# First layer's low part as a scan over threes, whole product on GpSimd, two waits on ScalarE, biases over three slots

### Which function is being tuned?

```python
# layer 0; xW = x @ Wx + b
a = xw_t + prev_h @ Wh
i, f, o = sigmoid(a[:, :H]), sigmoid(a[:, H:2*H]), sigmoid(a[:, 2*H:3*H])
g = tanh(a[:, 3*H:])
next_c = f * prev_c + i * g
next_h = o * tanh(next_c)
...
# layer 1 on x + hs of layer 0
fused = sigmoid(concatenate([x_t, h], -1) @ w_W + w_b)
hidden_state, output_state = split(fused, 2, axis=-1)
memory_state = x_t @ wx_W + wx_b + hidden_state * (h @ wh_W + wh_b)
h_new = output_state * h + (1 - output_state) * tanh(memory_state)
# result: (x + hs0) + hs1
```

### What does the change do?

The high part is written into a tile of threes (-64, 0, high), and ScalarE writes sigmoid(o) and tanh(c) into places 2 and 1 of threes whose place 0 is zero. One scan of VectorE over the 48 elements then leaves 64 o tanh(c) minus the high part, the low part, in every third place. VectorE's whole product is gone; GpSimd makes it once for each chunk, after h0_ready. Two waits that VectorE had at the first and second slot of a chunk stand on ScalarE, both at the first slot. TensorE reads h0 out of the tile of threes, and the four bias matmuls and some of the inputs are in other slots.

```diff
@@ ScalarE, slot
+                if tt == 0 and c >= 2 and t < STEPS:
+                    act.wait_ge(h0_whole, c - 1)
+                if tt == 0 and u // CH >= 2:
+                    act.wait_ge(out_ready, u // CH - 1)
...
-                    act.activation(o_gate[:, :], z_o[:, :], ACT.Sigmoid, scale=1 / ACC)
+                    act.activation(out_threes[:, t % RING, :, 2], z_o[:, :], ACT.Sigmoid, scale=1 / ACC)
                     act.wait_ge(cell_ready, t + 1)
-                    act.activation(t_cell[:, :], cell_of(t + 1), ACT.Tanh).then_inc(cell_tanh, 1)
+                    act.activation(out_threes[:, t % RING, :, 1], cell_of(t + 1), ACT.Tanh).then_inc(cell_tanh, 1)
@@ VectorE, slot
-                if l0 and tt == 0 and c >= 2:
-                    dve.wait_ge(x1_sum, c - 1)
-                if u > 0 and (u - 1) % CH == 0 and (u - 1) // CH >= 2:
-                    dve.wait_ge(out_ready, (u - 1) // CH - 1)
...
-                    V.scalar_tensor_tensor(out=h_part(h0_parts, 0), in0=halves(o_gate[:, :]), scalar=VS,
-                                           in1=halves(t_cell[:, :]), op0=ALU.mult, op1=ALU.mult)
-                    V.tensor_tensor(h0_all[:, i0, :], o_gate[:, :], t_cell[:, :], ALU.mult).then_inc(h0_whole, 1)
+                    V.scalar_tensor_tensor(out=h0_threes[:, 0, :, :, 2].rearrange("p k b -> p (k b)"),
+                                           in0=out_threes[:, i0, :, 2], scalar=VS, in1=out_threes[:, i0, :, 1],
+                                           op0=ALU.mult, op1=ALU.mult).then_inc(h0_high, 1)
...
-                    dve.wait_ge(h0_whole, t + 1)
-                    V.scalar_tensor_tensor(out=h_part(h0_parts, 1), in0=halves(h0_all[:, i0, :]), scalar=VS,
-                                           in1=h_part(h0_parts, 0), op0=ALU.mult, op1=ALU.subtract).then_inc(h0_ready, 1)
+                    dve.wait_ge(h0_high, t + 1)
+                    V.tensor_tensor_scan(out=h0_threes[:, 1].rearrange("p k b n -> p (k b n)"),
+                                         data0=out_threes[:, i0].rearrange("p s n -> p (s n)"),
+                                         data1=h0_threes[:, 0].rearrange("p k b n -> p (k b n)"), initial=0.0,
+                                         op0=ALU.mult, op1=ALU.subtract).then_inc(h0_ready, 1)
@@ GpSimd, once for each chunk
-                    pool.wait_ge(h0_whole, c * CH)
-                    pool.tensor_tensor(chunk(c - 1), h0_all[:, (c - 1) % 2 * CH:(c - 1) % 2 * CH + CH].rearrange("p t s -> p (t s)"),
-                                       chunk(c - 1), ALU.add).then_inc(x1_sum, 1)
+                    pool.wait_ge(h0_ready, c * CH)
+                    of = out_threes[:, (c - 1) % 2 * CH:(c - 1) % 2 * CH + CH].rearrange("p t s n -> p (t s) n")
+                    pool.tensor_tensor(h0_all[:, :], of[:, :, 1], of[:, :, 2], ALU.mult).then_inc(h0_whole, 1)
+                    pool.wait_ge(h0_whole, c)
+                    pool.tensor_tensor(chunk(c - 1), h0_all[:, :], chunk(c - 1), ALU.add).then_inc(x1_sum, 1)
@@ TensorE
+            def h0_of(k):
+                parts = h0_threes[:, :, k, :, 2].rearrange("p q b -> p b q")
+                return parts.unsqueeze(1).to_broadcast([P, 2, B, PART])
...
-                if tt == 0 and (more or have_x1):
-                    biases_in(other)
-                if tt == 1:
-                    first_inputs(4, 16)
-                if tt == 2:
-                    first_inputs(20, 32)
-                if tt == 3:
-                    second_inputs(4, 16)
+                if more or have_x1:
+                    if tt == 0:
+                        biases_in(other, 0)
+                        first_inputs(0, 4)
+                        biases_in(other, 3)
+                    if tt == 1:
+                        first_inputs(8, 12)
+                        biases_in(other, 1)
+                        first_inputs(12, 16)
+                    if tt == 2:
+                        first_inputs(20, 24)
+                        biases_in(other, 2)
+                        first_inputs(24, 28)
+                    if tt == 3:
+                        first_inputs(28, 32)
+                        second_inputs(4, 12)
...
                 if tt == 0:
-                    first_inputs(0, 4)
+                    first_inputs(4, 8)
...
                 if tt == 3:
-                    second_inputs(16, M1 * PER)
+                    second_inputs(12, M1 * PER)
```

More of the change, by code:

```diff
@@ L63, in recurrent_layers @@
         x1_parts = sb("x1_parts", [P, 2, K, CH, B, PART], F16)
-        h0_parts = sb("h0_parts", [P, K, B, PART], F16)
+        h0_threes = sb("h0_threes", [P, PART, K, B, 3], F16)
+        out_threes = sb("out_threes", [P, RING, S, 3])
         h1_parts = sb("h1_parts", [P, K, B, PART], F16)
-        h0_all = sb("h0_all", [P, RING, S])
+        h0_all = sb("h0_all", [P, CHUNK])
         h1_all = sb("h1_all", [P, RING, S, 2])
@@ L75, in recurrent_layers @@
         i_gate = sb("i_gate", [P, S])
-        o_gate = sb("o_gate", [P, S])
         cell_pairs = [sb(f"cell_pairs{i}", [P, 2 * S + 2]) for i in range(2)]
         f_pairs = sb("f_pairs", [P, 2 * S])
-        t_cell = sb("t_cell", [P, S])
         hid_fours = sb("hid_fours", [P, 4 * S])
@@ L126, in recurrent_layers @@
         cell_terms, cell_ready, cell_tanh = sem("cell_terms"), sem("cell_ready"), sem("cell_tanh")
-        h0_whole, h0_ready = sem("h0_whole"), sem("h0_ready")
+        h0_high, h0_ready, h0_whole = sem("h0_high"), sem("h0_ready"), sem("h0_whole")
+        threes_set = sem("threes_set")
         hid_summed, out_summed = sem("hid_summed"), sem("out_summed")
@@ L194, in _ @@
             pool.memset(keep_pairs[:, :], 0.0)
+            pool.memset(out_threes[:, :, :, 0], 0.0)
             for n, factor in enumerate((0.0, 1.0, 0.0, 1.0)):
@@ L310, in _ @@
             c3 = halves(cond[:, :])
-            V.tensor_scalar_mul(h_part(h0_parts, 0), c3, VS)
+            V.memset(h0_threes[:, :, :, :, 0], -VS)
+            V.memset(h0_threes[:, :, :, :, 1], 0.0).then_inc(threes_set, 1)
+            V.tensor_scalar_mul(h0_threes[:, 0, :, :, 2], c3, VS)
             V.tensor_scalar_mul(h_part(h1_parts, 0), c3, VS)
@@ L317, in _ @@
             dve.wait_ge(state_hi, 1)
-            for h in (h0_parts, h1_parts):
-                V.scalar_tensor_tensor(out=h_part(h, 1), in0=c3, scalar=VS, in1=h_part(h, 0),
-                                       op0=ALU.mult, op1=ALU.subtract).then_inc(state_ready, 1)
+            dve.wait_ge(threes_set, 1)
+            V.scalar_tensor_tensor(out=h0_threes[:, 1, :, :, 2], in0=c3, scalar=VS, in1=h0_threes[:, 0, :, :, 2],
+                                   op0=ALU.mult, op1=ALU.subtract).then_inc(state_ready, 1)
+            V.scalar_tensor_tensor(out=h_part(h1_parts, 1), in0=c3, scalar=VS, in1=h_part(h1_parts, 0),
+                                   op0=ALU.mult, op1=ALU.subtract).then_inc(state_ready, 1)
             dve.wait_ge(bias_split, 1)
@@ L413, in tile, with biases_in @@
                 return wparts[n][:, q, k, m * P:(m + 1) * P]
[L415 to L418, removed]
+            def biases_in(par, n):
+                banks, first, count = BANKS[n]
+                mm(banks[par][:, 0:count * SECTION].rearrange("p (n q) -> p n q", q=PART)[:, :, 0], bias_rows[:, :],
+                   chosen[:, first * SPAN:(first + count) * SPAN], start=True)
             def first_layer(par):
@@ L442, in with_spare, with h1_of @@
                 return bass.AP(sums.tensor, sums.offset, [step[0], [SPARE - sums.offset % 512, 2]] + step[1:])
+            def h0_of(k):
+                parts = h0_threes[:, :, k, :, 2].rearrange("p q b -> p b q")
+                return parts.unsqueeze(1).to_broadcast([P, 2, B, PART])
+            def h1_of(k):
+                return h1_parts[:, k].unsqueeze(1).to_broadcast([P, 2, B, PART])
             def recurrent(sums, tiles, matrix, h):
@@ L448, in recurrent @@
                             ins = mm(with_spare(sums[:, j]), tile(matrix, q, k, m),
-                                     h[:, k].unsqueeze(1).to_broadcast([P, 2, B, PART]))
+                                     h(k))
                 return ins
@@ L453, in _ @@
             pe.wait_ge(bias_ready, 1)
-            biases_in(0)
+            for n in range(len(BANKS)):
+                biases_in(0, n)
             pe.wait_ge(lo_ready, 1)
@@ L483, in slot @@
                         pe.wait_ge(h0_ready, t)
-                    recurrent(s_i[p0][:, tt], I, "wh0", h0_parts).then_inc(i_summed, 1)
+                    recurrent(s_i[p0][:, tt], I, "wh0", h0_of).then_inc(i_summed, 1)
                     if u > 0:
                         pe.wait_ge(z_hid_ready, u)
-                    recurrent(s_g[p0][:, tt], G, "wh0", h0_parts).then_inc(g_summed, 1)
+                    recurrent(s_g[p0][:, tt], G, "wh0", h0_of).then_inc(g_summed, 1)
                     if u > 0:
                         pe.wait_ge(z_out_ready, u)
```

(22 more changed lines are left out.)

### Where does the old version spend its time?

One profiled execution on the slowest core, in us unless ns is written; L12 is line 12 of the kernel. 1 busy time (PEld: TensorE's weight loads), 2 busy tenths in 40 slices (PEclk: granted clock), 3 DMA queues, 4 the chain that ended last, 5 costly groups with the idle time before them and its releaser, 6 DMA issues.

```text
span 1281.1 us, 86943 instructions
## 1 busy us (share of the span) xinstructions
PE 1139.2 (89%) x36360; PEld 1032.8 (81%) x36360; DVE 1121.4 (88%) x8208; ACT 884.1 (69%) x4102; POOL 312.5 (24%) x1074
## 2 busy tenths in 40 slices
PE   4899999999999999999999999999999999999995
PEld 3788888888888888888888888888888888888884
DVE  5888888888888888888888888888888888888886
ACT  4677777777777777777777777767777776777774
POOL 3122222222221222221222221222222222212211
PEclk8999999999999999999999999999999999999997
DMA  6000000000000000000000000000000000000000
GB/s 248 4 8 8 9 4 9 8 8 9 8 4 9 8 9 9 4 8 8 9 8 8 5 8 8 9 8 9 4 9 9 8 8 9 4 8 9 8 9 6
DMA packets 6072, 17.64 MB, mean 14 GB/s; under 512 B 784, under 2 KB 4912, under 8 KB 5296
## 3 DMA queue, kind: packets, MB, share of 16 engines
q1 hardware_dynamic: 5680, 12.09, 2.5%
HBM read 7.89 MB, written 4.19 MB: 9 GB/s over the span
## 4 chain that ended last, share of the span: by engine, by line
PE 63%; DVE 31%; issue 4%; ACT 1%; DMA 0%; DVEq 0%; POOLq 0%; POOL 0%; ACTq 0%
PE b_g_hid L410 24%; PE b_i L410 17%; PE b_o_mem L410 12%; PE b_f_out L410 10%; DVE z_hid L301 8%; DVE h_parts L383 6%; DVE h_parts L391 5%; DVE z_out L301 4%; DVE h_all L385 3%; DVE h_parts L339 1%; DVE h_parts L335 1%; DVE z_i L301 1%; DVE h_all L329 0%; DMA stage<-wx 0%; DVE wx_parts L296 0%
## 5 line engine op out<-in xcount | busy, mean ns | idle before, releaser
L410 PE MATMUL b_g_hid<-h_parts,wh_parts 128*128 128x32 f16 x8192 | 367.0, 177 | 18.8 <-DVE h_parts L339 18.5
L410 PE MATMUL b_o_mem<-h_parts,wh_parts 128*128 128x32 f16 x8192 | 360.0, 176 | 0.0
L410 PE MATMUL b_f_out<-h_parts,wh_parts 128*128 128x32 f16 x8192 | 360.0, 176 | 0.0
L410 PEld LDWEIGHTS b_g_hid<-h_parts,wh_parts 128*128 128x128 f16 x8192 | 274.8, 96 | 58.9 <-DVE h_parts L339 41.0
L410 PE MATMUL b_i<-h_parts,wh_parts 128*128 128x32 f16 x4096 | 187.6, 178 | 107.2 <-DVE h_parts L391 90.4
L410 PEld LDWEIGHTS b_o_mem<-h_parts,wh_parts 128*128 128x128 f16 x8192 | 277.4, 96 | 0.0
L410 PEld LDWEIGHTS b_f_out<-h_parts,wh_parts 128*128 128x128 f16 x8192 | 277.4, 96 | 0.0
L410 PEld LDWEIGHTS b_i<-h_parts,wh_parts 128*128 128x128 f16 x4096 | 136.4, 96 | 167.9 <-DVE h_parts L391 167.9
L241 POOL TENSOR_TENSOR xs<-h_all,xs 128x64 f32<-128x64 f32 x128 | 40.8, 319 | 912.3 <-DVE h_all L385 912.3
L267 ACT ACTIVATE i_gate<-z_i 128x16 f32<-128x16 f32 x512 | 110.5, 216 | 143.5 <-DVE z_i L301 143.5
L301 DVE TENSOR_REDUCE z_i<-b_i 128x16 f32<-128x32 f32 x512 | 98.2, 192 | 79.1 <-PE b_i L410 50.0
(11 more groups left out here) (55 smaller groups left out, 2217.7 us busy)
## 6 DMA issues: line engine op xcount, KB each, us to landing
out<-xs SPq DMA_DIRECT2D x32, 128.0 KB, 1.7
xs<-x SPq DMA_DIRECT2D x1, 3840.0 KB, 17.0
stage<-wx SPq DMA_DIRECT2D x1, 1024.0 KB, 4.8
stage<-wh SPq DMA_DIRECT2D x1, 1024.0 KB, 5.6
stage<-wx SPq DMA_DIRECT2D x1, 768.0 KB, 7.0
stage<-wh SPq DMA_DIRECT2D x1, 768.0 KB, 8.4
xs<-x SPq DMA_DIRECT2D x1, 256.0 KB, 5.1
bias<-biases SPq DMA_DIRECT2D x2, 8.0 KB, 4.3
```

The source lines that it names most:

```text
L410: return nc.tensor.matmul(o, w, rhs, start=start, stop=True, skip_group_check=True)
```

### How long did it take before?

| | |
|---|---|
| time, median of 3 runs | 1285.36 us |
| the profiled execution's own time, its span | 1283.11 us, 1281.1 us |
| busy: TensorE, VectorE, ScalarE, GpSimd | 89%, 88%, 69%, 24% of the span |
| chain that ended last, by engine | PE 63%, DVE 31%, issue 4%, ACT 1% |
| four slots from 638.87 us on, length | 2.48, 2.43, 2.35, 2.36 us |
| TensorE's mean granted clock over the span | 0.985 |
| idle of PE before matmuls into b_i, 400 to 1200 us | 64.7 us, 53.9 of it until L391 |

### What was expected?

The prediction took a recurrence with one round trip per slot as the bound. The tail (some 10 us at best) and the waits (9 to 18 us) were to give 1266 us, 1252 to 1285 in 8 of 10 cases.

### Faster or slower?

New time over old: 1.2586, so slower.

The kernel after the change takes 1617.88 us (median of 4 runs, 1616.91 to 1618.63) against 1285.38 us: ratio 1.2586, 95% interval 1.2564 to 1.2607. It is 332 us slower.

A forecast was written before the change was run, and what follows sets the result against it.

The forecast's parts named there:

- what counts is the chain, not the matmul count: TensorE idles 0.25 us before the next i tiles, so the round trip per slot, 2.36 us, sets the time.
- The rival: TensorE's strided h0 reading stretches eight i matmuls by 10 ns each, 0.08 us a slot, about 1305 us; slower: 0.17.
- Moving biases and inputs brings little: On TensorE: little gain, since z_hid already ends before ScalarE's tanh releases the high part; no size given.
- The four more input matmuls: At the end of the fourth slot on TensorE: they just fit into its idle time.
- The waits: Two VectorE waits moved to ScalarE: 0.07 us each, 18 us over 128 chunks; half may come back, so 9 to 18.
- The tail: Low part starts 0.09 us earlier, its scan takes 0.07 us more: net 0.02 us a slot, some 10 us at best.
- A few us in all: GpSimd's additional product may stretch some VectorE operations in the first slot, costing a few us in all.

### Why was the prediction wrong?

**The main cause.** TensorE reads the state of the first layer at a stride. With the two f16 parts in planes 96 bytes apart and the batches 6 bytes apart, the 32-column matmuls stand 40 ns from start to start instead of 25, 32 of them in each of 512 slots. This layout alone, put into the kernel before, took it from 1283 to 1467 us; the whole change with TensorE reading adjacent parts instead (those of the initial state in every slot) took 1318.6 us, against 1617.9 with the strided reading. The new places of the bias matmuls are the second cause: with the strided reading they are worth another 154 us (1464 us with the old places, 1618 with the new), with contiguous reading 15 us (1303.7 and 1318.6).

**How the 332 us add up.** By slots between 400 and 1000 us: a chunk of four took 9.70 us before; 11.02 us with the stride, scan and GpSimd's product but the old order, at full clock; 11.47 us with the new order, at full clock; 12.34 us as it ran. Times 128 chunks: 169 us for the first step, nearly all the stride's, 58 us for the new order, 111 us for the half clock. The sum, 338 us, is near the measured 332.

**The step that failed: "what counts is the chain, not the matmul count", with the eight i matmuls as TensorE's only stretch on that chain.** The prediction saw TensorE idle 0.25 us ahead of a slot and took the rest of its matmuls to be off the chain. With the strided tile alone in the kernel before, TensorE still idles 0.17 us there, and the slot is longer all the same: VectorE's sums z_i, z_g and z_f come 0.33 and 0.32 us apart, as the stretched tiles end, z_f starts 1.16 us after the i tiles instead of 0.85, and the high part 2.14 us instead of 1.82. So the 24 matmuls of i, g and f came onto the chain, and a fourth slot takes 2.68 us instead of 2.36. In the whole change TensorE is the bound besides: it is busy 96% of the span and makes 89% of the chain (63% before), and VectorE waits up to 0.80 us for the hid tiles, the first of the second layer.

**The rival was named, and mis-sized.** The way to slower was a strided reading that stretches the eight i matmuls by 10 ns, 0.08 us a slot, 1305 us. It is 15 ns, and 24 matmuls count: 0.32 us in a fourth slot, four times that price. Neither the new order nor the clock was in that sum. The forecast gave slower 17 in 100.

**What in the layout costs.** Parts 32 bytes apart with adjacent batches: 30 ns, 1331 us. Batches 6 bytes apart with adjacent parts: 25 ns, 1287 us. Parts 96 bytes and batches 6 bytes apart: 40 ns, 1467 us. So columns read one after another that lie far apart cost, and more so when the parts lie further apart and the batches are spread too. The Trainium skill, page "Advanced Engine Details and Errata", section "SBUF Cachelines", says that SBUF has 16-byte lines, that at least two hits on a line are needed to absorb the access latency, and "Different cacheline per access: performance penalty". The traces agree in direction: with adjacent parts every pair shares a line or nearly so and nothing is lost. Why 30 ns in one case and 40 in the other, that sentence does not say, and no run here separates it.

**"Moving biases and inputs brings little" failed.** With contiguous reading a place where a bias matmul stands alone between others took 0.27 to 0.37 us, 1.25 us for the four of a chunk, while four in a row took 0.62 us before. A bias matmul reads 64 partitions, its neighbours 128; that this is the reason was not tested. The lone biases make the hid tiles late: in the third slot of a chunk z_hid started at 803.84 us, after the end of the tanh at 803.82, and the high part, behind it on VectorE, 0.12 us after that end instead of 0.03. That slot is 0.08 us longer than with the old order, 11 of the 15 us. With the strided reading the high part started 0.66 us after the tanh's end in such a slot. The four more input matmuls at the end of the fourth slot fitted with contiguous reading (2.36 us, as before); with the strided reading the next i tiles start 0.44 us on average after the start of the low part's scan there, against 0.32 in the first two slots.

**The clock.** The granted clock was 0.985 before, 0.986 with the new order and contiguous reading, 0.938 with the strided tile alone, 0.952 with the stride and the old order, and 0.71 with both. So neither alone brings it down for long. In one fall, TensorE had run strided matmuls at 40 ns, a second slot with a lone bias, and the next strided ones when the clock went to half at about 1010.1 us; it was busy for 6.71 of the 7 us before. Why this mixture does it is open.

**The waits: right, and given back in part.** VectorE's two additional waits were priced at 0.07 us each, half of it to come back on ScalarE. With contiguous reading and the old order an ordinary second slot takes 2.36 us, 0.06 us less than before. In every fourth chunk, where GpSimd splits a new group of inputs there, it takes 2.81 against 2.73 us, and over all chunks 2.47 against 2.50. In the first slot ScalarE gives it back: z_i starts 0.41 us after the i tiles instead of 0.47, but i_gate 0.71 us instead of 0.70.

**The tail: nothing gained.** Without the whole product the low part was to start 0.09 us earlier, and the scan to take 0.07 us longer. Both sizes were good: in the kernel after, the scan starts 0.21 us after the high part, where the low part started 0.29 us after it, and takes 257 ns instead of 180. The two cancel: high part to i tiles is 0.54 us with contiguous reading in slots without GpSimd beside it, as before. The 10 us of that term were not there.

**"A few us in all" for GpSimd: too small.** With reading and order both undone the kernel took 1303.7 us, 21.6 us over before, and the first slot alone was 0.165 us longer, 21 us. As i_gate starts there when it did before, the loss lies behind it: beside GpSimd's operations, later by its additional product, the second layer's scan takes 0.33 us (0.21 in the second slot), the high part 0.24 (0.19) and the low part's scan 0.31 (0.26). This part is read from the trace; the product was not taken away by itself.

### What carries over to other kernels?

When a tile's layout is changed for one engine, look at every engine that reads it: here a layout made for VectorE's scan cost TensorE 15 ns in each matmul that reads it. Keep elements that a matmul reads one after another adjacent. Bias matmuls cost less here in one row than one by one between others. Before calling an engine's work slack, ask of each of its tiles who will wait for it once all its instructions are stretched: here 24 matmuls came onto the chain, though TensorE still idled at the end of the slot.

### What did the runs show that was not expected?

- 32-column matmuls stand 25 ns apart when the two parts are adjacent, 30 ns with parts 32 bytes apart, 40 ns with parts 96 bytes and batches 6 bytes apart; the 40 ns are the same at 2.4 and at 1.2 GHz. The 25 ns agree with the Trainium skill, page "TensorE: Matmul & The Clock Gate", section "Wait — 56ns, not 53.3ns?", which gives about 25 ns as the least distance.
- Two changes that leave the clock above 0.93 each, the strided tile (0.938) and the new order (0.986), give 0.71 together.
- A 64-partition matmul alone among 128-partition ones cost 0.27 to 0.37 us with its surroundings; no run separates the number of partitions from what else sets it apart.
